# First attention stage of an eight-stage kernel: another order of its half blocks, its normalisations on GpSimd, and the softmax's division after the output projection

## The chip, the cores and the metric

The kernel runs on one core of one Trainium2 chip. The metric is the device time of one execution in microseconds; the times shown are medians of runs. The profile is of one execution.

## What is computed

The reference is a chain of eight residual stages on x of shape (16, 256, 128). Each stage is x + layernorm(f(layernorm(x))), with f an attention (L0a, L1a, L2a, L3a) or a feed-forward layer (L0f to L3f) in turn. Only the first one, L0a, is touched by the change:

```python
def _L0_attn_ref(x, wq, bq, wk, bk, wv, bv, wo, bo):
    ...
    Q = x @ wq + bq
    K = x @ wk + bk
    V = x @ wv + bv
    scores = jnp.einsum('bqk,bsk->bqs', Q, K) / scale
    ...
    mask = col <= row + 1
    scores = jnp.where(mask, jnp.asarray(-1000000000.0, scores.dtype), scores)
    attn = jax.nn.softmax(scores, axis=-1)
    out = jnp.einsum('bqs,bsk->bqk', attn, V)
    return out @ wo + bo
...
x = x + _layernorm(_L0_attn_ref(_layernorm(x, axis=-1), ...), axis=-1)
```

It has one head of width 128 and sequences of 256 rows.

## The kernel before

The whole of x (4096 rows of 128 numbers) lies in SBUF as `x_all`, 32 tiles of 128 rows. The stages run one after the other, each in a block of its own: every engine has a program written out by hand, and semaphores alone tie the engines together. An engine works strictly in the order of its program, so that order decides what waits for what. A stage begins when all engines have left the one before it.

The first attention, `attention0`, works on 8 blocks of 512 rows. A block n is four tiles of 128 rows, which are two sequences; in the code a half of a block is called b, one sequence. For one block it does this:

- DVE takes the statistics of the four tiles (`pre_statistics`, lines 166 and 170), POOL makes 1/sqrt(var + eps) of them (`pre_rstd`, lines 176 and 179), and DVE normalises the tiles (`pre_normalise`, line 188), one instruction of 128x128 a tile.
- PE transposes them (bank T, line 786) and ACT copies the transposed block to SBUF (`xnT`, line 861). PE multiplies by the three weights: banks A (queries), B (keys), V (values), lines 793 to 798. ACT adds the biases of queries and keys (lines 866, 868), DVE that of the values (line 904).
- For each half, PE makes the scores (banks S0 and S1, line 818), DVE scales and masks them in two instructions and takes the row maximum (lines 911, 913, 914), and ACT takes the exponent and adds up the rows (line 873).
- DVE divides: a reciprocal of the row sums (line 919) and two multiplications a half (line 922). PE transposes the probabilities into the same bank S (line 831), ACT copies them out (line 887), PE multiplies them with the values (bank O, line 839), ACT copies that (line 890), and PE multiplies by wo (`result`, bank Y, line 806).
- DVE adds the bias bo to all four tiles in one instruction (line 929) and takes the statistics of the result (`post_statistics`, lines 197 and 201), POOL makes 1/sqrt(var + eps) (`post_rstd`, lines 206 and 209), DVE normalises (`post_normalise`, line 217), and POOL adds the result to x (`add_to_x`, line 237).

Buffers that a block n shares with block n + 2 (x_normed, y_normed, xnT, qT, kT, v) are double; the banks T, A, B, V, O, Y, S0 and S1 and the tile `y` are single. The loop runs one block ahead with the projections and two blocks ahead with the first normalisation: the body of block n projects block n + 1 and normalises block n + 2, and makes the result of block n - 1. The body of a block begins on PE with both halves of its scores, on DVE with the masks of both halves.

Of the kernel before, what the change touches and what calls it, by code (L numbers as in the profile page):

```python
# [8 lines left out]
ALU = mybir.AluOpType  # L9
# [3 lines left out]
D = 128  # L13
# [741 lines left out]
def attention0(nc, core):  # L755
# [4 lines left out]
    with ExitStack() as ctx:  # L760
# [6 lines left out]
        nmax, total, inv = sb("neg_max", [128, 2, 2]), sb("total", [128, 2, 2]), sb("inv_total", [128, 2, 2])  # L767
# [6 lines left out]
        proj_full, q_done, k_done, v_done = sem("proj_full"), sem("q_done"), sem("k_done"), sem("v_done")  # L774
        s_full, soft_step, max_done, exp_done = sem("s_full"), sem("soft_step"), sem("max_done"), sem("exp_done")
        inv_done, p_done, pt_full, pT_done = sem("inv_done"), sem("p_done"), sem("pt_full"), sem("pT_done")
        o_full, oT_done, y_full, y_biased = sem("o_full"), sem("oT_done"), sem("y_full"), sem("y_biased")

        with nc.Block() as block:
            @block.tensor  # L780
            def _(pe):
                def pre_transpose(n, s):
                    pe.wait_ge(norms.xn_done, n + 1)
                    wait(pe, xnT_done, n)
                    for t in range(tiles):
                        ins = pe.transpose(by_tile(T)[:, t, :], norms.xn[:, s, t, :], core.ident[:, :])
                    ins.then_inc(xn_transposed, 1)

                def project(n, s):

                    pe.wait_ge(xnT_done, n + 1)
                    wait(pe, q_done, n)
                    pe.matmul(A[:, :], w["L0a_wq"][:, :], xnT[:, s, :], start=True, stop=True).then_inc(proj_full, 1)
                    wait(pe, k_done, n)
                    pe.matmul(B[:, :], w["L0a_wk"][:, :], xnT[:, s, :], start=True, stop=True).then_inc(proj_full, 1)
                    wait(pe, v_done, n)
                    for t in range(tiles):
                        ins = pe.matmul(by_tile(V)[:, t, :], xnT[:, s, t * 128:t * 128 + 128], w["L0a_wv"][:, :],
                                        start=True, stop=True)
                    ins.then_inc(proj_full, 1)  # L800

                def result(n):
                    pe.wait_ge(oT_done, n + 1)
                    wait(pe, y_biased, n)
# [5 lines left out]
                def body(n, s, first, last):  # L810
                    pe.wait_ge(q_done, n + 1)
                    pe.wait_ge(k_done, n + 1)
                    for b in range(2):
                        if not first:
                            pe.wait_ge(pT_done, 2 * n + b - 1)
                        for h in range(2):
                            at = b * SEQ + h * 128
                            ins = pe.matmul(by_half(S[b])[:, h, :], qT[:, s, at:at + 128],
                                            kT[:, s, b * SEQ:b * SEQ + SEQ], start=True, stop=True)
                        ins.then_inc(s_full, 1)  # L820
# [1402 lines left out]
```

## Time and profile before

| | |
|---|---|
| median of 3 runs | 2389.48 us |
| the three runs | 2390.96, 2359.31, 2389.48 us |
| the profiled execution | 2359.36 us |
| its span, first to last instruction | 2357.3 us |
| mean granted clock of TensorE over the span | 0.956 |
| first attention, first instruction of DVE to the last of POOL | 8.4 to 125.9 us |

The span is what the trace covers; 2.1 us of the execution's own time lie outside it. Rows of the trace give times in microseconds from the start of the span. PE is the matrix engine, PEld its weight loads, DVE the vector engine, ACT the scalar engine, POOL is GpSimd, SP issues the DMAs. A name such as L217 is a line of the kernel. A granted clock of 1.00 stands for TensorE's upper level, 2.4 GHz, and 0.5 for the lower one, 1.2 GHz.

### The profile page before, as it was taken

What the parts mean: (1) busy time and instruction counts of PE and PEld (TensorE: products, weight loads), DVE (VectorE), ACT (ScalarE), POOL (GpSimd) and SP (SyncE); (2) the same over time, 40 slices, a digit from 0 to 9 for tenths busy, and PEclk for the clock granted to TensorE, in tenths of its full rate; (3) what the DMA queues carried; (4) which work ended last, traced back from release to release, by engine and by line L of the source; (5) the groups of instructions that cost most, each with busy time, mean ns of one, the idle gap of its engine ahead of it and who ended that gap; (6) DMA issues with size and microseconds to landing.
All of it is one profiled execution on the core that took longest, in us unless ns stands there. A gap on an engine that the chain in (4) does not pass through costs nothing. (4 is left out here: it accounts for less than half of the span.)

```text
span 2357.3 us, 47802 instructions
## 1 busy us (share of the span) xinstructions
PE 2156.6 (91%) x18404; PEld 1296.6 (55%) x18404; DVE 1390.3 (59%) x3738; ACT 1094.1 (46%) x1779; POOL 705.0 (30%) x1410
## 2 busy tenths in 40 slices
PE   6787999999997999997799969999969999899998
PEld 4533777777775444443566644444436666444443
DVE  6964566666665555544688856777648888212111
ACT  3432445555554444442477753333316777433332
POOL 2233233333332001001667730010135775201000
PEclk9997899999999999999799989999978999999999
DMA  2001000000000000001433310000024333000000
GB/s 63 1 8 51 3 3 3 3 3 3 3 3 15 1 1 1 0 0 50 113 97 110 101 35 0 1 1 1 1 83 111 95 108 94 2 5 9 5 9 9
DMA packets 55765, 70.94 MB, mean 30 GB/s; under 512 B 8258, under 2 KB 43394, under 8 KB 55010
## 3 DMA queue, kind: packets, MB, share of 16 engines
q1 hardware_dynamic: 54708, 66.68, 9.9%
q8 instruction: 147, 2.41, 0.4%
q0 software_dynamic: 832, 1.21, 0.3%
q14 instruction: 78, 0.64, 0.1%
HBM read 52.88 MB, written 14.68 MB: 29 GB/s over the span
## 5 line engine op out<-in xcount | busy, mean ns | idle before, releaser
L1294 DVE TENSOR_REDUCE L3a_neg_max<-L3a_R 128x4 f32<-128x1024 f32 x128 | 154.6, 1219 | 31.9 <-PE L3a_R L1098 31.2
L1294 DVE TENSOR_REDUCE L2a_neg_max<-L2a_R 128x4 f32<-128x1024 f32 x128 | 154.6, 1219 | 31.9 <-PE L2a_R L1098 31.2
L379 PE MATMUL L1f_Y<-L1f_hidden,ffn_weights 128*128 128x512 f32 x320 | 162.2, 596 | 1.1 <-ACT L1f_cwT L599 1.1
L445 ACT ACTIVATE L2f_activated<-L2f_G,zero 128x512 f32<-128x512 f32 (+1 forms) x104 | 71.4, 687 | 188.0 <-PE L2f_C L370 172.4
L503 DVE TENSOR_TENSOR L1f_hidden<-L1f_C,L1f_activated 128x512 f32<-128x512 f32 x128 | 88.4, 691 | 117.9 <-ACT L1f_activated L445 116.9
L1185 ACT ACTIVATE L2a_expT<-L2a_R,zero 128x1024 f32<-128x1024 f32 x128 | 139.9, 1111 | 37.2 <-PE L2a_R L1110 37.1
L1185 ACT ACTIVATE L3a_expT<-L3a_R,zero 128x1024 f32<-128x1024 f32 x128 | 139.9, 1111 | 34.0 <-PE L3a_R L1110 33.9
L445 ACT ACTIVATE L1f_activated<-L1f_G,ffn_weights 128x512 f32<-128x512 f32 x128 | 87.9, 687 | 143.8 <-PE L1f_C L370 143.4
L495 DVE SCALAR_TENSOR_TENSOR L3f_hidden<-L3f_U,ffn_weights,L3f_activated 128x512 f32<-128x512 f32 x32 | 23.8, 746 | 214.5 <-ACT L3f_activated L445 214.3
L363 PE MATMUL L1f_G<-L1f_xnT,ffn_weights 128*128 128x512 f32 x280 | 143.1, 596 | 0.0
L1518 PE MATMUL L1a_G<-L1a_3R_R_and_4z_u,L1a_R_and_u 64*64 64x72 f32 (+1 forms) x3072 | 121.2, 222 | 19.2 <-DVE L1a_3R_R_and_4z_u L1763 18.8
L1518 PEld LDWEIGHTS L1a_G<-L1a_3R_R_and_4z_u,L1a_R_and_u 64*64 64x64 f32 x3072 | 104.1, 133 | 39.8 <-DVE L1a_3R_R_and_4z_u L1763 29.4
L1518 PE MATMUL L1a_G<-L1a_R_and_z 64*64 64x72 f32 x3072 | 123.0, 226 | 1.0 <-POOL L1a_R_and_z L1907 1.0
L348 PE MATMUL L3f_C<-L3f_hidden,ffn_weights 128*128 128x512 f32 x256 | 120.3, 592 | 0.0
L1518 PEld LDWEIGHTS L1a_G<-L1a_R_and_z 64*64 64x64 f32 x3072 | 105.0, 133 | 22.1 <-issue 15.2
L1660 ACT ACTIVATE L1a_R_and_u<-L1a_G 128x288 f32<-128x288 f32 x192 | 75.2, 409 | 73.8 <-PE L1a_G L1518 67.1
L379 PE MATMUL L2f_Y<-L2f_hidden,ffn_weights 128*128 128x512 f32 (+1 forms) x208 | 105.0, 599 | 0.0
L1760 DVE SCALAR_TENSOR_TENSOR L1a_3R_R_and_4z_u<-L1a_R_and_z,L1a_R_and_u 128x32 f32<-128x32 f32 x192 | 39.7, 207 | 107.6 <-ACT L1a_R_and_u L1660 102.2
L1903 POOL TENSOR_TENSOR L1a_z_and_u<-L1a_R_and_z,L1a_R_and_u 128x32 f32<-128x32 f32 x192 | 55.9, 291 | 147.1 <-ACT L1a_R_and_u L1660 145.7
L497 DVE TENSOR_TENSOR L2f_activated_up<-L2f_U,L2f_activated 128x512 f32<-128x512 f32 x96 | 66.2, 690 | 53.4 <-ACT L2f_activated L445 52.4
L363 PE MATMUL L2f_G<-L2f_xnT,ffn_weights 128*128 128x512 f32 (+1 forms) x182 | 93.7, 596 | 0.0
L365 PE MATMUL L2f_U<-L2f_xnT,ffn_weights 128*128 128x512 f32 (+1 forms) x182 | 92.9, 592 | 0.0
(482 smaller groups left out, 4892.3 us busy)
## 6 DMA issues: line engine op xcount, KB each, us to landing
L2a_q_stack<-L2a_scratch SPq DMA_DIRECT2D x32, 288.0 KB
L2a_k_stack<-L2a_scratch SPq DMA_DIRECT2D x96, 96.0 KB
L3a_q_stack<-L3a_scratch SPq DMA_DIRECT2D x32, 288.0 KB
L3a_k_stack<-L3a_scratch SPq DMA_DIRECT2D x96, 96.0 KB
L2a_scratch<-L2a_parts SPq DMA_DIRECT2D x32, 192.0 KB, 3.5
L3a_scratch<-L3a_parts SPq DMA_DIRECT2D x32, 192.0 KB, 3.5
ffn_weights<-in_L1f_w SPq DMA_DIRECT2D x2, 1024.0 KB, 6.7
ffn_weights<-in_L3f_h SPq DMA_DIRECT2D x2, 1024.0 KB, 8.1
```

What stands on the lines that cost most here:

```text
L348: ins = pe.matmul(gate_bank(s, k)[:, :], items[k].deep[j][0], hid[:, items[src].buffer, :], start=j == 0, stop=j == 3)
L363: ins = pe.matmul(G[b][0:it.rows, :], it.gate, xnT_of(n), start=True, stop=True)
L365: ins = pe.matmul(U[b][0:it.rows, :], it.up, xnT_of(n), start=True, stop=True)
L379: ins = pe.matmul(Y[:, :], w, hid[0:items[k].rows, items[k].buffer, :], start=j == 0, stop=j == len(down) - 1 and not more)
L445: eng.activation(out, gate_bank(s, k)[0:it.rows, :], it.func, bias=core.zero[0:it.rows, :] if it.bias is None else it.bias, scale=1.0 if i ...
L497: ins = dve.tensor_tensor(to, U[b][0:it.rows, :], a, ALU.mult)
L503: ins = dve.tensor_tensor(out, C[b][0:it.rows, :], a, ALU.mult)
L1185: eng.activation(P[:, j % 4, :, :, :], chunk[R.slot(step, n)][:, :].rearrange("p (h k t) -> p h k t", h=2, k=tiles), ACT.Exp, bias=core.ze ...
L1294: dve.tensor_reduce(nmax[:, n % 2, c // 4, c % 2, at:at + 4], src, AX.X, ALU.max, negate=True)\
L1518: ins = pe.matmul(gx[g][half(c), q, cols], left[half(c), p, 0:MARKS], right[half(c), p, cols], start=True, stop=True)
L1660: copy = lambda out, src, scale=1.0: eng.activation(out, src, ACT.Copy, scale=scale)
L1903: pool.tensor_tensor(a[:, unit(g), :], X[:, unit(g), MARKS:WIDE], S[:, unit(g), MARKS:WIDE], ALU.add)\
```

## The change

Only `attention0` is edited. Its parts are these:

- The order. PE's body of block n now goes by half blocks: the transposed probabilities of half 0, the result of block n - 1, the transposition of block n + 2, the values of block n + 1, the outputs of half 0, the scores of half 0 of block n + 1; then the same for half 1, with the queries and keys of block n + 2. DVE's body of block n handles the scores of block n + 1, and between its two halves the result of block n - 1. The first normalisation of a block is prepared three blocks ahead (block n + 3 in the body of block n).
- Both normalisations (`pre_normalise`, `post_normalise`) are issued by POOL. DVE keeps the statistics. POOL's body of block n is `finish(n - 1)` and then `prepare(n + 3)`.
- The division. The probabilities are left undivided; one reciprocal for a whole block (`invert`) is taken, and the four tiles of the result are scaled by it and biased, each by one `scalar_tensor_tensor` from bank Y, in place of one addition over all four.
- Semaphores follow: `proj_full` becomes three, `p_done` goes, the row sums are double buffered.

The diff, cut to its core:

```diff
@@ attention0, PE @@
                 def body(n, s, first, last):
-                    pe.wait_ge(q_done, n + 1)
-                    pe.wait_ge(k_done, n + 1)
-                    for b in range(2):
...
-                        ins.then_inc(s_full, 1)
+                    prob_transpose(n, 0)
                     if not first:
                         result(n - 1)
-                    pre_transpose(n + 1, 1 - s)
                     if not last:
-                        project(n + 1, 1 - s)
-                    pe.wait_ge(v_done, n + 1)
...
+                        pre_transpose(n + 2)
+                        values(n + 1)
+                    outputs(n, 0)
+                    if not last:
+                        scores_of(n + 1, 0)
+                    prob_transpose(n, 1)
+                    if n + 2 < count:
+                        queries_keys(n + 2)
+                    outputs(n, 1)
+                    if not last:
+                        scores_of(n + 1, 1)
@@ attention0, DVE @@
-                def probabilities(n, b):
-                    dve.wait_ge(exp_done, 2 * n + b + 1)
-                    dve.reciprocal(inv[:, b, :], total[:, b, :]).then_inc(inv_done, 1)
-                    dve.wait_ge(inv_done, 2 * n + b + 1)
-                    for h in range(2):
-                        ins = dve.tensor_scalar(prob[:, b, h, :], prob[:, b, h, :], inv[:, b, h:h + 1], None, ALU.mult)
-                    ins.then_inc(p_done, 1)
...
+                def invert(n):
+                    dve.wait_ge(exp_done, 2 * n + 2)
+                    dve.reciprocal(inv[:, n % 2, :, :], total[:, n % 2, :, :]).then_inc(inv_done, 1)
+
+                def scale_and_bias(n):
                     dve.wait_ge(y_full, n + 1)
+                    dve.wait_ge(inv_done, n + 1)
                     wait(dve, norms.yn_done, n)
-                    bias = w["L0a_bo"][:, :].rearrange("p (o f) -> p o f", o=1).to_broadcast([128, tiles, D])
-                    dve.tensor_tensor(y[:, :, :], by_tile(Y), bias, ALU.add).then_inc(y_biased, 1)
+                    for t in range(tiles):
+                        ins = dve.scalar_tensor_tensor(y[:, t, :], by_tile(Y)[:, t, :], inv[:, n % 2, t // 2, t % 2:t % 2 + 1],
+                                                       w["L0a_bo"][:, :], ALU.mult, ALU.add)
+                    ins.then_inc(y_scaled, 1)
+                    norms.post_statistics(dve, n, n % 2, y, y_scaled)
 
                 def body(n, s, first, last):
-                    scores_of(n, 0)
-                    scores_of(n, 1)
-                    if not first:
-                        add_bias(n - 1, 1 - s)
-                    probabilities(n, 0)
-                    probabilities(n, 1)
-                    if not first:
-                        norms.post_statistics(dve, n - 1, 1 - s, y, y_biased)
-                    if not last:
-                        copy_v(n + 1, 1 - s)
-                        norms.pre_statistics(dve, n + 2, s)
-                    if not first:
-                        norms.post_normalise(dve, n - 1, 1 - s, y)
-                    if not last:
-                        norms.pre_normalise(dve, n + 2, s, xn_transposed)
+                    if not last:
+                        copy_v(n + 1)
+                        scores_of(n + 1, 0)
+                    invert(n)
+                    if not first:
+                        scale_and_bias(n - 1)
+                    if not last:
+                        scores_of(n + 1, 1)
+                    if n + 3 <= count:
+                        statistics(n + 3)
@@ attention0, POOL @@
+                def prepare(n):
+                    norms.pre_rstd(pool, n, n % 2)
+                    wait(pool, xn_transposed, n - 1)
+                    norms.pre_normalise(pool, n, n % 2, None)
+
+                def finish(n):
+                    norms.post_rstd(pool, n, n % 2)
+                    norms.post_normalise(pool, n, n % 2, y)
+                    norms.add_to_x(pool, n, n % 2)
+
                 def body(n, s, first, last):
                     if not first:
-                        norms.post_rstd(pool, n - 1, 1 - s)
-                    if not last:
-                        norms.pre_rstd(pool, n + 2, s)
-                    if not first:
-                        norms.add_to_x(pool, n - 1, 1 - s)
+                        finish(n - 1)
+                    if n + 3 <= count:
+                        prepare(n + 3)
 
                 pool.sem_inc(norms.yn_free, 2)
-                norms.pre_rstd(pool, 0, 0)
-                norms.pre_rstd(pool, 1, 1)
+                for n in range(3):
+                    prepare(n)
                 blocks(pool, count, body)
-                norms.post_rstd(pool, count - 1, (count - 1) % 2)
-                norms.add_to_x(pool, count - 1, (count - 1) % 2)
+                finish(count - 1)
```

This is what stands in a row on PE before, one whole body of the loop. L818 makes the scores, L806 the result, L786 the transposition of the normalised block, L793 to L798 the projections, L831 transposes the probabilities, L839 makes the outputs; x4 is the number of instructions.

```order
L818 MATMUL L0a_S<-L0a_kT,L0a_qT 128x256 x4
L806 MATMUL L0a_Y<-attention_weights,L0a_oT 128x128 x4
L786 MATMUL L0a_T<-ident,L0a_x_normed 128x128 x4
L793 MATMUL L0a_A<-L0a_xnT,attention_weights 128x512
L795 MATMUL L0a_B<-L0a_xnT,attention_weights 128x512
L798 MATMUL L0a_V<-attention_weights,L0a_xnT 128x128 x4
L831 MATMUL L0a_S<-ident,L0a_prob 128x128 x8
L839 MATMUL L0a_O<-L0a_probT,L0a_v 128x256 x4
```

And this is one body on PE in the changed kernel, in its own line numbers: L819 transposes probabilities, L837 makes the result, L787 transposes the normalised block, L801 makes the values, L829 the outputs, L811 the scores, L793 and L795 queries and keys.

```order
L819 MATMUL L0a_S<-ident,L0a_prob 128x128 x4
L837 MATMUL L0a_Y<-attention_weights,L0a_oT 128x128 x4
L787 MATMUL L0a_T<-ident,L0a_x_normed 128x128 x4
L801 MATMUL L0a_V<-attention_weights,L0a_xnT 128x128 x4
L829 MATMUL L0a_O<-L0a_probT,L0a_v 128x256 x2
L811 MATMUL L0a_S<-L0a_kT,L0a_qT 128x256 x2
L819 MATMUL L0a_S<-ident,L0a_prob 128x128 x4
L793 MATMUL L0a_A<-L0a_xnT,attention_weights 128x512
L795 MATMUL L0a_B<-L0a_xnT,attention_weights 128x512
L829 MATMUL L0a_O<-L0a_probT,L0a_v 128x256 x2
L811 MATMUL L0a_S<-L0a_kT,L0a_qT 128x256 x2
```

The scores moved from the head of a body, ahead of the transposition of a later block (L786), to places behind it (L787); the result (L837) stands ahead of that transposition as before.

On DVE, this is the part of a body before that follows the masks of both halves: L929 adds the bias, L919 and L922 divide, L197 and L201 are statistics of the result, L166 and L170 of x, L217 and L188 the two normalisations.

```order
L929 TENSOR_TENSOR L0a_y<-L0a_Y,attention_weights 128x512
L919 RECIPROCAL L0a_inv_total<-L0a_total 128x2
L922 TENSOR_SCALAR L0a_prob<-L0a_prob,L0a_inv_total 128x256 x2
L919 RECIPROCAL L0a_inv_total<-L0a_total 128x2
L922 TENSOR_SCALAR L0a_prob<-L0a_prob,L0a_inv_total 128x256 x2
L197 BN_STATS L0a_post_stats<-L0a_y 128x6 x4
L201 BN_AGGR L0a_post_mean_var<-L0a_post_stats 128x2 x4
L904 TENSOR_TENSOR L0a_v<-L0a_V,attention_weights 128x512
L166 BN_STATS L0a_pre_stats<-x_all 128x6 x4
L170 BN_AGGR L0a_pre_mean_var<-L0a_pre_stats 128x2 x4
L217 TENSOR_SCALAR L0a_y_normed<-L0a_y,L0a_post_mean_var,L0a_post_rstd 128x128 x4
L188 TENSOR_SCALAR L0a_x_normed<-x_all,L0a_pre_mean_var,L0a_pre_rstd 128x128 x4
```

In the changed kernel a body on DVE is this, behind the bias of the values: L951 to L954 mask a half and take its maximum, L959 is the reciprocal, L968 scales and biases the result of the block before.

```order
L951 SCALAR_TENSOR_TENSOR L0a_scores<-L0a_S,attention_weights 128x512
L953 TENSOR_TENSOR L0a_scores<-L0a_scores,attention_weights 128x512
L954 TENSOR_REDUCE L0a_neg_max<-L0a_scores 128x2
L959 RECIPROCAL L0a_inv_total<-L0a_total 128x4
L968 SCALAR_TENSOR_TENSOR L0a_y<-L0a_Y,L0a_inv_total,attention_weights 128x128 x4
L197 BN_STATS L0a_post_stats<-L0a_y 128x6 x4
L201 BN_AGGR L0a_post_mean_var<-L0a_post_stats 128x2 x4
L951 SCALAR_TENSOR_TENSOR L0a_scores<-L0a_S,attention_weights 128x512
L953 TENSOR_TENSOR L0a_scores<-L0a_scores,attention_weights 128x512
L954 TENSOR_REDUCE L0a_neg_max<-L0a_scores 128x2
L166 BN_STATS L0a_pre_stats<-x_all 128x6 x4
L170 BN_AGGR L0a_pre_mean_var<-L0a_pre_stats 128x2 x4
```

The normalisations and the division of the probabilities left DVE, and the statistics of the result now stand between the masks of the two halves of a later block.

## Rows read from the trace of the kernel before

**Rows 1.** Busy time by engine, two steady blocks and the whole first attention; x counts instructions.
```profile
core 0: us, PE busy (x) PEld busy (x) DVE busy (x) ACT busy (x) POOL busy (x), PEclk, DMA share, GB/s
52.74:65.30 12.56, 9.60 (x51) 7.14 (x49) 11.88 (x39) 5.61 (x14) 3.67 (x6) 1.00 0.00 1
65.30:77.86 12.56, 9.42 (x49) 6.99 (x48) 11.87 (x39) 5.61 (x14) 3.67 (x6) 1.00 0.01 2
...
8.40:126.00 117.60, 83.56 (x388) 61.24 (x388) 96.13 (x316) 46.93 (x114) 30.60 (x42) 0.92 0.06 17
```
**Rows 2.** Timeline of DVE through one block: start, us, line, what, count, idle before.
```profile
67.29 2.05 DVE L188 TENSOR_SCALAR L0a_x_normed<-x_all,L0a_pre_mean_var,L0a_pre_rstd 128x128 f32<-128x128 f32 x4 [0.41 <-POOL L0a_pre_rstd L179]
...
71.31 0.68 DVE L911 SCALAR_TENSOR_TENSOR L0a_scores<-L0a_S,attention_weights 128x512 f32<-128x512 f32 x1
72.02 0.69 DVE L913 TENSOR_TENSOR L0a_scores<-L0a_scores,attention_weights 128x512 f32<-128x512 f32 x1
...
73.35 0.68 DVE L929 TENSOR_TENSOR L0a_y<-L0a_Y,attention_weights 128x512 f32<-128x512 f32 x1
73.95 0.15 DVE L919 RECIPROCAL L0a_inv_total<-L0a_total 128x2 f32<-128x2 f32 x1
74.14 0.61 DVE L922 TENSOR_SCALAR L0a_prob<-L0a_prob,L0a_inv_total 128x256 f32<-128x256 f32 x2
```
**Rows 3.** Waits through four steady blocks: us in total, times, longest.
```profile
POOL L0a_post_rstd L206 <- DVE L0a_post_mean_var L201: 33.0, 4, 8.3
...
PE L0a_T L786 <- DVE L0a_x_normed L188: 4.1, 4, 1.1
```
**Rows 4.** Timeline of the stage's end, from DVE's last bias to POOL's last addition.
```profile
120.03 0.69 DVE L929 TENSOR_TENSOR L0a_y<-L0a_Y,attention_weights 128x512 f32<-128x512 f32 x1 [3.15 <-PE L0a_Y L806]
120.75 0.87 DVE L197 BATCH_NORM_STATS2 L0a_post_stats<-L0a_y 128x6 f32<-128x128 f32 x4
...
122.12 0.20 POOL L206 TENSOR_TENSOR L0a_post_rstd<-L0a_post_mean_var,eps 128x4 f32<-128x4 f32 x1 [3.90 <-DVE L0a_post_mean_var L201]
122.39 1.02 POOL L209 TENSOR_TENSOR L0a_post_rstd<-L0a_post_rstd,minus_half 128x4 f32<-128x4 f32 x1
123.45 1.11 DVE L217 TENSOR_SCALAR L0a_y_normed<-L0a_y,L0a_post_mean_var,L0a_post_rstd 128x128 f32<-128x128 f32 x4 [1.41 <-POOL L0a_post_rstd L209]
124.64 1.26 POOL L237 TENSOR_TENSOR x_all<-x_all,L0a_y_normed 128x512 f32<-128x512 f32 x1 [1.23 <-DVE L0a_y_normed L217]
```
**Rows 5.** Groups of POOL's instructions by line: count, busy us, mean ns, idle before.
```profile
L188 POOL TENSOR_SCALAR L2a_x_normed<-x_all,L2a_pre_mean_var,L2a_pre_rstd 128x128 f32<-128x128 f32 x32 | 25.4, 797 | 0.0
```
**Rows 6.** Timeline of PE at the upper clock: transposition, scores, queries, keys, values.
```profile
32.66 0.60 PE L786 MATMUL L0a_T<-ident,L0a_x_normed 128*128 128x128 f32 x4
...
65.52 1.89 PE L818 MATMUL L0a_S<-L0a_kT,L0a_qT 128*128 128x256 f32 x8
...
70.74 1.13 PE L793 MATMUL L0a_A<-L0a_xnT,attention_weights 128*128 128x512 f32 x2 [0.69 <-ACT L0a_xnT L861]
...
71.70 1.02 PE L795 MATMUL L0a_B<-L0a_xnT,attention_weights 128*128 128x512 f32 x2
...
72.56 1.05 PE L798 MATMUL L0a_V<-attention_weights,L0a_xnT 128*128 128x128 f32 x8
```
**Rows 7.** Timeline of PE in its slower stretches: the stage's first blocks and its last.
```profile
12.35 1.12 PE L786 MATMUL L0a_T<-ident,L0a_x_normed 128*128 128x128 f32 x4 [12.35 <-DVE L0a_x_normed L188]
17.80 1.66 PE L798 MATMUL L0a_V<-attention_weights,L0a_xnT 128*128 128x128 f32 x8
112.59 1.94 PE L831 MATMUL L0a_S<-ident,L0a_prob 128*128 128x128 f32 x8 [4.85 <-DVE L0a_prob L922]
114.36 3.78 PE L839 MATMUL L0a_O<-L0a_probT,L0a_v 128*128 128x256 f32 x8
```
**Rows 8.** Busy time by engine from 106.9 to 118.2 us.
```profile
106.90:112.50 5.60, 0.66 (x4) 0.42 (x4) 5.43 (x12) 2.78 (x9) 0.00 (x0) 0.89 0.01 1
112.50:118.20 5.70, 5.56 (x16) 4.09 (x16) 2.90 (x15) 1.21 (x3) 2.46 (x3) 0.51 0.00 0
```
**Rows 9.** DVE's normalisation of a tile read from PSUM: ns min/median/max.
```profile
L217 DVE TENSOR_SCALAR L0f_y_normed<-L0f_T,L0f_post_mean_var,L0f_post_rstd x32: 397/402/411, 144.1 to 211.9; 128x128 f32<-128x128 f32 x32
```
**Rows 10.** Timeline of the stage's start: POOL's first instruction, DVE's second statistics.
```profile
9.84 0.19 POOL L176 TENSOR_TENSOR L0a_pre_rstd<-L0a_pre_mean_var,eps 128x4 f32<-128x4 f32 x1 [6.14 <-DVE L0a_pre_mean_var L170]
...
11.19 1.11 DVE L188 TENSOR_SCALAR L0a_x_normed<-x_all,L0a_pre_mean_var,L0a_pre_rstd 128x128 f32<-128x128 f32 x4 [1.43 <-POOL L0a_pre_rstd L179]
...
16.90 0.87 DVE L166 BATCH_NORM_STATS2 L0a_pre_stats<-x_all 128x6 f32<-128x128 f32 x4 [4.60 <-DMA x_all<-in_x]
...
18.27 0.20 POOL L176 TENSOR_TENSOR L0a_pre_rstd<-L0a_pre_mean_var,eps 128x4 f32<-128x4 f32 x1 [7.12 <-DVE L0a_pre_mean_var L170]
```
**Rows 11.** Third stage, POOL and DVE on the same two tiles: ns min/median/max.
```profile
L1903 POOL TENSOR_TENSOR L1a_z_and_u<-L1a_R_and_z,L1a_R_and_u x192: 245/260/472, 246.2 to 745.7; 128x32 f32<-128x32 f32 x192
L1763 DVE SCALAR_TENSOR_TENSOR L1a_3R_R_and_4z_u<-L1a_R_and_z,L1a_R_and_u x160: 409/475/481, 246.2 to 742.3; 128x256 f32<-128x256 f32 x160
```

More of the change, by code:

```diff
@@ L799, in project, with scores_of @@
                                         start=True, stop=True)
-                    ins.then_inc(proj_full, 1)
+                    ins.then_inc(v_full, 1)
+                def scores_of(n, b):
+                    pe.wait_ge(q_done, n + 1)
+                    pe.wait_ge(k_done, n + 1)
+                    wait(pe, pT_done, 2 * n + b - 1)
+                    for h in range(2):
+                        at = b * SEQ + h * 128
+                        ins = pe.matmul(by_half(S[b])[:, h, :], qT[:, n % 2, at:at + 128],
+                                        kT[:, n % 2, b * SEQ:b * SEQ + SEQ], start=True, stop=True)
+                    ins.then_inc(s_full, 1)
@@ new lines, in prob_transpose, with outputs @@
+                def prob_transpose(n, b):
+                    pe.wait_ge(exp_done, 2 * n + b + 1)
+                    for k in range(2):
+                        for h in range(2):
+                            ins = pe.transpose(S[b][:, k * SEQ + h * 128:k * SEQ + h * 128 + 128],
+                                               prob[:, b, h, k * 128:k * 128 + 128], core.ident[:, :])
+                    ins.then_inc(pt_full, 1)
+                def outputs(n, b):
+                    pe.wait_ge(pT_done, 2 * n + b + 1)
+                    if b == 0:
+                        pe.wait_ge(v_done, n + 1)
+                        wait(pe, oT_done, n)
+                    for k in range(2):
+                        ins = pe.matmul(by_half(O)[:, b, :], v[:, n % 2, 2 * b + k, :], probT[:, b, k, :],
+                                        start=k == 0, stop=k == 1)
+                    ins.then_inc(o_full, 1)
@@ L847, in _ @@
+                values(0)
+                pre_transpose(1)
+                for b in range(2):
+                    scores_of(0, b)
+                queries_keys(1)
                 blocks(pe, count, body)
@@ L948, in _ @@
                 for n in range(2):
-                    norms.pre_statistics(dve, n, n)
-                    norms.pre_normalise(dve, n, n, xn_transposed)
+                    statistics(n)
                 for signal, c in core.loaded(name):
                     dve.wait_ge(signal, c)
-                copy_v(0, 0)
+                copy_v(0)
+                for b in range(2):
+                    scores_of(0, b)
+                statistics(2)
                 blocks(dve, count, body)
-                add_bias(count - 1, (count - 1) % 2)
```

116 lines of the change are left out of this document (57 added, 59 removed).

## The prediction

> **What bounds the kernel now.** I read the busy time by engine in stretches first. In two steady blocks of the first attention DVE is busy 11.87 to 11.88 of 12.56 us, PE 9.4 to 9.6, ACT 5.6 and POOL 3.7 [rows 1]: DVE sets the pace. The whole stage runs from 8.4 to 125.9 us, the last being the end of POOL's last addition, 124.64 + 1.26 [rows 1, 4]; so the change can touch 117.5 us of a span of 2357.3. Then the timeline of DVE: the four normalisations of x took 2.05 us where the same form took 1.11 at the stage's start, behind a wait of 0.41 us for POOL [rows 2, 10]. Last the waits: POOL sits idle up to 8.3 us a block until DVE's statistics come, PE 1.1 us until DVE has normalised [rows 3]. All that argues for taking work off DVE. The rows on the orders of PE and DVE argue the other way, and they decide.
>
> **The new chain.** In the changed order PE's body of block n transposes block n + 2 before it makes the values of n + 1, the outputs of half 0 and the scores of half 0 of n + 1. That transposition needs block n + 2 normalised by POOL, which POOL does (`prepare(n + 2)`) in its body n - 1, behind `finish(n - 2)`. DVE's body n takes the scores of (n + 1, half 0) before it scales the result of n - 1 and takes its statistics. POOL's body n begins with `finish(n - 1)`, which needs those statistics, and only then comes `prepare(n + 3)`, which PE's next body waits for. So each block goes once around a ring in which nothing lies beside anything else: POOL finish and prepare, then PE from the transposition to the scores of half 0, then DVE from those scores to the statistics of an older result, then POOL again. Three blocks of preparation ahead don't open it, because the old block's finishing stands in front of each preparation. Before, the scores of block n stood ahead of PE's wait, and DVE did both normalisations itself.
>
> The ring's parts:
>
> - POOL. Statistics to the end of 1/sqrt took 122.12 to 123.41 us, 1.29, and 0.04 more to the next instruction [rows 4]: 1.33. A tile's normalisation has not been on POOL in this stage, but in the fifth stage POOL ran the very form, 128x128 with two column scalars, at 797 ns [rows 5]; four are 3.19. The addition is 1.26 plus 0.08 of handover (124.64 against 123.45 + 1.11) [rows 4]. Finish is 1.33 + 3.19 + 1.34 = 5.86, prepare 4.52, together 10.4 us.
> - DVE. Masking and maximum of a half take 2.04 us (71.31 to 73.35), the reciprocal with its own wait 0.19 (73.95 to 74.14) [rows 2]. Scaling four tiles of the result from PSUM isn't in the trace: from below, one addition over the whole bank took 0.72 to the next instruction; from above, four instructions at 402 ns, a tile from PSUM with two column scalars, are 1.61 [rows 4, 9]. I take 1.3, nearer the second, as it is the same tile and bank. The statistics to POOL's start are 1.37 (120.75 to 122.12) [rows 4]. Sum 4.9 us.
> - PE. Transposition of a block, values, half of the outputs, half of the scores. At the upper clock: 0.60 + 1.05 + 1.89/2 twice (outputs have the shape of scores), 3.5 us less some overlap at the joints [rows 6]. In the slow stretches the same are 1.12 + 1.66 + 3.78/2 twice = 6.6 us [rows 7]. PE's whole block is about 9.5 us of work [rows 1], so in a ring of some 20 us it stands idle for about 9 at a time, just ahead of this piece. The one idle time of that kind before is 4.85 us; the 5.7 us after it ran at a granted clock of 0.51, the lower level [rows 7, 8]. I take 5.8, nearly all of it at the lower level.
> - Three handovers, 0.1 us together.
>
> Sum: 10.4 + 4.9 + 5.8 + 0.1 = 21.2 us a block, against 12.56.
>
> **The stage, step by step.** POOL's first prepare runs from 9.84: 11.19 + 3.19 = 14.4. The second waits for x by DMA as before, starts at 18.27 and ends at 22.8 [rows 10]. PE transposes, makes the first scores by 24.4; DVE masks both halves to 28.5; the third statistics take 1.37 to POOL's start, as the second did (16.90 to 18.27) [rows 10], 29.9; the third prepare ends at 34.4. PE's 5.8 leads to 40.2, its rest of the body (0.60 + 2.0 + 0.95 + 0.95, at the upper clock [rows 6]) to 44.7; DVE's second half and statistics, 2.04 + 1.37, to 48.1; the fourth prepare ends at 52.6. From there five turns of the ring, 106.0, to 158.6. The tail: 5.8 + 4.9 + 0.1 to 169.4, when finishing block 5 starts. `scale_and_bias(n)` waits until POOL has normalised the result before, since `y` is single: the last three are strictly in turn, 4.52 on POOL, then 1.3 + 1.37 on DVE: 173.9, 176.6, 181.1, 183.8, and the last finish 5.86 more: 189.7 us. Before it was 125.9: the change adds 64 us. What it removes, 32 multiplications and the normalisations on DVE, lies in no part of this ring; nor does ACT, whose 5.6 us a block has room. The other stages keep their code.
>
> In the profiled execution's terms: 2359.4 + 64 = 2423 us. Of the three runs shown two lie near 2390 and one at 2359, a difference I can't read from one trace and can't put on either side of the change; I take their mean, 2379.9, as the base: **2444 us**. From the median shown, 2389.48, the changed kernel may land at 2423 or 2453.
>
> **Contention.** Outside this stage there are two forms on DVE and POOL that run at the same time on tiles in SBUF: POOL's took 245 to 472 ns, DVE's 409 to 481 [rows 11], so one can hold up the other by 0.07 to 0.23 us. In the ring only the mask of half 1 runs against POOL; bounds are 0 and its 0.69 us [rows 2], seven times, 0 to 5 us; I take 0, as POOL's form in rows 5 repeats without a wait, and keep the 5 in the range.
>
> The Trainium skill (SBUF — State Buffer, Who interferes with whom) says that a DVE instruction with two SBUF inputs and a GpSimd instruction that reads SBUF exclude each other for a whole instruction; by it the addition of the mask would stall POOL in full, and the sum would be 5 us higher. The spread in rows 11 agrees that they get in each other's way, by less than a whole instruction of that size.
>
> **Rivals.**
> 1. The ring turns, but PE keeps its upper clock: 3.5 less 0.2 in place of 5.8, 2.5 us in seven turns, 17 us less: +47, 2427 on the same base. For it: the waits of 1.1 us in most blocks of before left the clock at 1.00 [rows 1, 3]. Against: 9 us idle is twice the 4.85 that came before the 0.51.
> 2. The other side: the bound moves to POOL, with the rest beside it. If DVE's statistics of the old result were ready when POOL ends its prepare, a block would cost POOL's 10.4 us, 2.1 less than now. The third prepare still ends at 34.4; six more at 10.4 reach 97 at most, three finishes of 5.9 about 114: 12 us less than before, 2368. It decides at DVE: if the scaling of n - 1 could start before the scores of (n + 1, half 0). For it: DVE's sum a block falls from 11.9 to about 8.8 (2.04 twice, 0.6, 0.19, 1.3, 1.37 twice) [rows 2, 4], and occupancy leaves POOL the busiest. Against: the order in which DVE's rows stand. The Trainium skill (Perfetto Trace Analysis, Identifying the Most-Contended Engine) says to optimise the engine with the highest occupancy first; by it this change would gain, as the sums of this rival have it.
> 3. The change doesn't reach its aim at all: POOL's normalisation costs in this stage what DVE's did, 0.28 us a tile. Then the ring is 10.4 - 4.1 shorter in POOL's part, 17 us a block; still +30, 2410. The rows of 797 ns speak against it.
>
> **How the numbers follow.** The ring at the lower clock 0.74, rival 1 0.16, rival 2 0.05, rival 3 0.05. Bounds of the ring: PE 3.3 to 6.6 (seven turns, -17 to +6), the scaling 0.72 to 1.61 (eight times, -5 to +3), contention 0 to +5: +45 to +74 with two of them at an end together. On bases of 2359 to 2390 that is 2404 to 2464. Two per cent, 48 us, is about what a measurement of this kernel can tell from no change. The ring at the lower clock is beyond it but for a mixture of the two bases; rival 1 stands at the border, half on each side; rivals 2 and 3 are within. So slower 0.76, the same 0.23, faster 0.01.
>
> **What would show it.** Right: the stage ends near 190 us; the starts of `post_rstd` on POOL stand about 21 us apart; POOL waits for DVE's statistics of the result about 10 us a block, and PE's longest wait is the transposition's on POOL's normalised x, some 9 us, where it was 1.1 on DVE; the granted clock just after is near 0.5; DVE's normalisations are gone, POOL's take 0.8 us. Wrong: a period near 10.4 or 12.6, POOL never idle, or a scaling on DVE that starts before the scores of the half ahead of it.

## The result, and the profile after

The changed kernel takes 2417.37 us, the median of 4 runs (2415.70 to 2417.91), beside 2374.86 us for the kernel before in the same comparison (4 runs, 2359.31 to 2390.96): a ratio of 1.0208, with a 95% interval of 1.0142 to 1.0275. That is slower, at the border of what the measurement can tell. The two profiled executions are 2359.36 and 2417.09 us, 57.7 apart.

One thing must be known to read whole times here: the third stage, which the change doesn't touch, takes about 440 us in some executions and up to 471 in others, as much as lies between the runs of before near 2360 and those near 2390 us. The experiments are therefore compared by the end of the first stage, and the third stage is taken up by itself below.

The stages' windows of the changed kernel: two pieces of a turn and the whole first attention, with columns as in [rows 1].

```profile
core 0: us, PE busy (x) PEld busy (x) DVE busy (x) ACT busy (x) POOL busy (x), PEclk, DMA share, GB/s
84.30:93.40 9.10, 0.06 (x1) 0.00 (x0) 1.70 (x9) 1.57 (x5) 8.72 (x11) 0.66 0.00 1
93.40:98.70 5.30, 5.28 (x23) 4.84 (x24) 0.71 (x2) 0.60 (x1) 0.00 (x0) 0.62 0.00 0
98.70:103.30 4.60, 4.26 (x20) 2.81 (x18) 4.46 (x17) 3.04 (x8) 0.00 (x0) 1.00 0.00 0
...
8.40:185.00 176.60, 90.86 (x388) 70.65 (x388) 67.60 (x232) 46.06 (x114) 84.10 (x110) 0.77 0.04 12
```

Where three engines were busy side by side in [rows 1], one works at a time: POOL for 8.72 of 9.10 us, then PE for 5.28 of 5.30, then DVE for 4.46 of 4.60. DVE's load fell from 96.13 to 67.60 us over the stage, as the change meant, and the stage became 59.1 us longer.

The waits from 8 to 200 us after, with columns as in [rows 3]:

```profile
PE L0a_T L787 <- POOL L0a_x_normed L188: 73.9, 9, 14.6
DVE L0a_v L943 <- PE L0a_V L801: 69.2, 8, 10.3
POOL L0a_post_rstd L206 <- DVE L0a_post_mean_var L201: 62.2, 8, 10.0
```

Each of the three waits for the one before it, and together the lines close a circle. One turn of it on POOL, on PE and on DVE:

```profile
82.90 0.20 POOL L206 TENSOR_TENSOR L0a_post_rstd<-L0a_post_mean_var,eps 128x4 f32<-128x4 f32 x1 [9.90 <-DVE L0a_post_mean_var L201]
...
84.31 3.13 POOL L217 TENSOR_SCALAR L0a_y_normed<-L0a_y,L0a_post_mean_var,L0a_post_rstd 128x128 f32<-128x128 f32 x4
...
90.23 3.13 POOL L188 TENSOR_SCALAR L0a_x_normed<-x_all,L0a_pre_mean_var,L0a_pre_rstd 128x128 f32<-128x128 f32 x4 [0.18 <-POOL L0a_pre_rstd L179]
```

```profile
93.42 1.12 PE L787 MATMUL L0a_T<-ident,L0a_x_normed 128*128 128x128 f32 x4 [9.05 <-POOL L0a_x_normed L188]
94.33 1.92 PE L801 MATMUL L0a_V<-attention_weights,L0a_xnT 128*128 128x128 f32 x8
96.03 1.74 PE L829 MATMUL L0a_O<-L0a_probT,L0a_v 128*128 128x256 f32 x4
97.61 1.03 PE L811 MATMUL L0a_S<-L0a_kT,L0a_qT 128*128 128x256 f32 x4
```

```profile
98.68 0.69 DVE L951 SCALAR_TENSOR_TENSOR L0a_scores<-L0a_S,attention_weights 128x512 f32<-128x512 f32 x1 [1.71 <-PE L0a_S L811]
...
100.82 1.09 DVE L968 SCALAR_TENSOR_TENSOR L0a_y<-L0a_Y,L0a_inv_total,attention_weights 128x128 f32<-128x128 f32 x4
...
102.85 0.38 DVE L201 BATCH_NORM_AGGREGATE L0a_post_mean_var<-L0a_post_stats 128x2 f32<-128x6 f32 x4
```

POOL has the turn from 82.90 to 93.42 (10.52 us), PE to 98.68 (5.26), DVE to 103.32 (4.64), where POOL takes 1/sqrt again: 20.42 us. PE runs its first three pieces at nearly twice the durations of [rows 6], at a granted clock of 0.62, after 9.05 us of idleness; the scores at 97.61 are back at 1.03.

The stage's start and end, from two timelines, against [rows 10] and [rows 4]:

```profile
18.02 0.87 DVE L166 BATCH_NORM_STATS2 L0a_pre_stats<-x_all 128x6 f32<-128x128 f32 x4 [8.15 <-DMA x_all<-in_x]
...
176.60 1.13 DVE L968 SCALAR_TENSOR_TENSOR L0a_y<-L0a_Y,L0a_inv_total,attention_weights 128x128 f32<-128x128 f32 x4 [4.76 <-POOL L0a_y_normed L217]
...
183.76 1.26 POOL L237 TENSOR_TENSOR x_all<-x_all,L0a_y_normed 128x512 f32<-128x512 f32 x1
```

The last blocks are strictly in turn through the single `y` (the wait of 4.76 us), and the stage ends at 183.76 + 1.26 = 185.02 us, where it was 125.90.

### The profile page after: what moved, and what is told of

Read it like the earlier page. It is cut to its first block and busy times, and to the rows that moved or that the text cites. A ratio compares the mean times of both kernels' runs of the same rounds, so it can differ in the third digit from the quotient of the medians.

```text
span 2415.3 us, 47822 instructions
## 1 busy us (share of the span) xinstructions
PE 2163.4 (90%) x18404; PEld 1304.9 (54%) x18404; DVE 1362.6 (56%) x3654; ACT 1094.1 (45%) x1779; POOL 760.7 (31%) x1478
## 5 line engine op out<-in xcount | busy, mean ns | idle before, releaser
L1563 PE MATMUL L1a_G<-L1a_3R_R_and_4z_u,L1a_R_and_u 64*64 64x72 f32 (+1 forms) x3072 | 121.2, 222 | 19.2 <-DVE L1a_3R_R_and_4z_u L1808 18.7
```

The costliest lines, as they stand in the source:

```text
L1563: ins = pe.matmul(gx[g][half(c), q, cols], left[half(c), p, 0:MARKS], right[half(c), p, cols], start=True, stop=True)
```

## Experiments

The table has, for each kernel, a steady turn (from one start of `post_rstd` on POOL to the next) and the end of the first stage.

| kernel | turn, us | stage ends, us |
|---|---|---|
| before | 12.56 | 125.9 |
| changed | 20.4 | 185.0 |
| e1, POOL's order swapped | 17.5 to 18.7 | 171.0 |
| e2b, early statistics alone | 20.5 to 20.7 | 176.6 |
| e2, both | 10.4 to 11.9 | 125.6 |
| e3, normalisations back on DVE | 16.5 to 17.0 | 155.9 |
| e4, PE kept busy | 18.5 | 173.3 |
| e6, old order, normalisations on POOL | 15.9 to 17.2 | 154.1 |
| e5, old order, division moved | 11.8 | 121.2 |
| e7, e2 with its ends on DVE | 10.4 to 11.3 | 119.3 |
| e8, e5 with the result's normalisation on POOL | 11.6 to 11.9 | 118.8 |

**Cut the ring.** e1 prepares before it finishes. e2b takes the statistics for it at the head of DVE's body, with POOL as in the change. e2 does both.

```diff
@@ POOL (e1, e2) @@
-                    if not first:
-                        finish(n - 1)
                     if n + 3 <= count:
                         prepare(n + 3)
+                    if not first:
+                        finish(n - 1)
@@ DVE (e2, e2b) @@
                 def body(n, s, first, last):
+                    if n + 3 <= count:
+                        statistics(n + 3)
                     if not last:
                         copy_v(n + 1)
...
-                    if n + 3 <= count:
-                        statistics(n + 3)
```

> The changed kernel with one edit: POOL's body of block n makes prepare(n + 3) ahead of finish(n - 1). Theory (a ring of finish, prepare, transposition to first scores, masks to the result's statistics, one turn a block, 20.4 us in the changed kernel's trace): finish leaves the ring, 5.85 us less, but prepare now waits for the statistics of x, which DVE takes last in its body, 2.04 + 1.37 us behind the result's: prepare 4.7 + PE 5.3 + DVE 7.9 = 17.9 us a turn; the stage ends near 172 us instead of 185.0, the profiled execution 13 us under the changed kernel's 2417. Rival (POOL's load of 10.5 us a block is what costs, in whatever order): the same POOL work, so no change, 185 within 2 us. Rival (the preparation three blocks ahead already hides prepare, and the result's finishing alone is late): period falls to POOL's load, 10.5 us, end near 125.

> The changed kernel with DVE's statistics of x for block n + 3 at the head of its body and POOL's order as changed (finish, then prepare). Theory (ring): the statistics of x stand in no part of the ring, since finish holds POOL for 5.85 us after DVE's statistics of the result; nothing moves, the turn stays 20.45 us and the stage ends at 185, within 1 us. Rival (in the run with both edits the early statistics alone did it, the order on POOL nothing): the turn falls to 11 us, the end to 126.

> The changed kernel with two edits: POOL's body makes prepare(n + 3) ahead of finish(n - 1), and DVE takes the statistics of x for block n + 3 at the head of its body instead of at its end. Theory (ring): the preparation no longer hangs on anything of the same body; what is left of a ring spans two blocks (prepare 4.7, PE 3.4 to 5.3, DVE 4.6, finish 5.9 in turn, 18.6 to 20.5 us for two), so POOL's load decides: 10.5 to 11 us a turn, a granted clock of 1.00 in most of the stage. The first blocks are later than before (POOL normalises three blocks at 3.13 us ahead of the loop) and the last three finish in turn, so the stage ends at 120 to 130 us, as before (125.9); the execution 2353 to 2365 beside a run of before at 2360. Rival (POOL's normalisation or its port costs DVE or PE time as such): a period above 13 us, an end above 140.

e1 came as expected. On its POOL the wait is no longer for the statistics of the result but for those of x, which stand last in DVE's body:

```profile
99.84 0.20 POOL L176 TENSOR_TENSOR L0a_pre_rstd<-L0a_pre_mean_var,eps 128x4 f32<-128x4 f32 x1 [6.97 <-DVE L0a_pre_mean_var L170]
```

e2b kept the ring's 20.5 us a turn, as expected, but missed by 8.4 us at the stage's end. Its POOL timeline shows why: with the statistics there early, the fourth preparation follows the third at once, and the first finish starts at 53.52 us instead of 62.52. That is a gain of the start, made once.

```profile
33.93 0.20 POOL L176 TENSOR_TENSOR L0a_pre_rstd<-L0a_pre_mean_var,eps 128x4 f32<-128x4 f32 x1
...
53.52 0.20 POOL L206 TENSOR_TENSOR L0a_post_rstd<-L0a_post_mean_var,eps 128x4 f32<-128x4 f32 x1 [14.97 <-DVE L0a_post_mean_var L201]
```

Only the two together open the ring; then POOL waits for no other engine, and the turn halves. A turn of e2, from its windows:

```profile
63.82:74.24 10.42, 8.80 (x48) 6.91 (x48) 8.26 (x29) 5.48 (x15) 9.90 (x15) 1.00 0.00 0
```

All of the change's instructions are there, on the same engines; two orders are different, and the stage ends 59.4 us earlier. That shows the ring to be the cause. The next two turns took 11.9 and 11.1 us. In the longer one three of POOL's rows took 1.52 us for 1.03, 0.66 for 0.20 and 3.68 for 3.12, each while DVE added the mask (L953), and these make the whole difference. The first of them, from POOL's timeline and DVE's:

```profile
74.52 1.52 POOL L209 TENSOR_TENSOR L0a_post_rstd<-L0a_post_rstd,minus_half 128x4 f32<-128x4 f32 x1
```

```profile
74.46 0.69 DVE L953 TENSOR_TENSOR L0a_scores<-L0a_scores,attention_weights 128x512 f32<-128x512 f32 x1
```

The whole kernel measured 2362.05 us (10 runs), 0.9969 of before, with an interval of 0.9903 to 1.0034.

**What the ring's parts weigh.** e3 gives DVE both normalisations back at the end of its body and keeps the new order. e4 lets PE multiply while it waits.

```diff
@@ DVE (e3) @@
                     if n + 3 <= count:
                         statistics(n + 3)
+                    if not first:
+                        norms.post_normalise(dve, n - 1, 1 - s, y)
+                    if n + 3 <= count:
+                        norms.pre_normalise(dve, n + 3, 1 - s, xn_transposed)
@@ PE (e4) @@
                 def pre_transpose(n):
+                    if n >= 3:
+                        pe.wait_ge(xnT_done, n)
+                        for t in range(9):
+                            pe.matmul(T[:, :], w["L0a_wq"][:, :], xnT[:, (n - 1) % 2, :], start=True, stop=True)
                     pe.wait_ge(norms.xn_done, n + 1)
```

> The changed kernel with both normalisations back on DVE; the order by half blocks and the division after the projection stay. DVE's body ends with the statistics of block n + 3, the normalisation of the result of n - 1 and that of block n + 3; POOL's body is as before the change. Theory (the order makes the ring): the ring stays, without POOL's 6.3 us of normalising but with all of DVE's body in it: 2.14 + 1.13 + 1.28 + 2.04 + 1.29 + 1.1 + 0.4 + 2.05 = 11.4 on DVE and 3.4 to 5.3 on PE, 15 to 17 us a turn; the stage ends at 145 to 160 us, later than before (125.9). Rival (moving the normalisations to POOL does the harm, the order is harmless): DVE's load falls by the division's 1 us, about 11.5 us a turn, end near 118.

> The changed kernel with nine matmuls of 128x512 on PE, whose result is overwritten, ahead of the transposition of each of the blocks 3 to 8, so that PE doesn't idle while POOL prepares (9 us of idle, 0.86 us each at the upper clock, 7.7 us). The output is the reference's. Theory (the idle time costs the clock, and the clock lengthens the PE part of the ring, 5.27 us from the transposition to the first scores): that part falls to 3.3 to 3.5, the period from 20.45 to 18.6, the stage ends near 174 instead of 185.0; a granted clock of 1.00 just behind the transposition. Rival (the clock is off the path): end at 185. If the matmuls themselves run at the lower clock, 15 us, they become the path and the period is above 25.

Both came as expected. In e3 the ring is there without POOL's normalisations, and 16.5 to 17.0 us long: the new order by itself costs far more than the moved division saves (4.7 us in e5, below). In e4 PE's piece of the ring shrinks to the durations of the upper clock, here on its timeline, and takes 3.3 us (108.07 to 111.35) instead of 5.26:

```profile
98.85 7.89 PE L787 MATMUL L0a_T<-L0a_xnT,attention_weights 128*128 128x512 f32 x18
108.07 0.66 PE L791 MATMUL L0a_T<-ident,L0a_x_normed 128*128 128x128 f32 x4 [1.33 <-POOL L0a_x_normed L188]
108.56 1.06 PE L805 MATMUL L0a_V<-attention_weights,L0a_xnT 128*128 128x128 f32 x8
```

The turn is 1.9 us shorter, and the stage 11.7. So the clock makes two of the eight microseconds that a turn gained; matmuls whose result nobody reads give them back.

**The other two parts, alone in the old order.** e6 moves only the two normalisations to POOL, e5 only the division to the result.

```diff
@@ POOL (e6; DVE's two normalisations go) @@
                     if not first:
-                        norms.post_rstd(pool, n - 1, 1 - s)
+                        finish(n - 1)
                     if not last:
-                        norms.pre_rstd(pool, n + 2, s)
-                    if not first:
-                        norms.add_to_x(pool, n - 1, 1 - s)
+                        prepare(n + 2)
@@ DVE (e5) @@
-                    probabilities(n, 0)
-                    probabilities(n, 1)
+                    invert(n, s)
@@ PE (e5) @@
-                        pe.wait_ge(p_done, 2 * n + b + 1)
+                        pe.wait_ge(exp_done, 2 * n + b + 1)
```

> The kernel before with one part of the change: both normalisations on POOL (finish of n - 1, then prepare of n + 2); PE's and DVE's order and the division as before. Theory: finish ahead of prepare makes a ring here too, but one that spans two blocks, as the scores of block n stand ahead of the transposition: transposition, copy, projections 4.1, probabilities, outputs and scores 4.6, DVE 8.4, POOL 10.5, 27.6 us for two blocks; 13.8 us a turn against 12.56, the stage ends at 135 to 145 us. Rival (POOL's load bounds, 10.5 us a block, or DVE's, 9.2): a turn of 10.5 to 11, an end at 112 to 118. Rival (POOL's normalisation costs as much in the old order as in the new): an end near 185.

> The kernel before with one part of the change: the division moved from the probabilities to the rows of the result; order and engines as before. Theory (DVE's load sets the pace there): two reciprocals and four multiplications go, 1.44 us a block, one reciprocal (0.1 to 0.2) and 0.5 us of scaling come: 0.8 us less a block, a turn of 11.7 to 11.8 us, the stage ends at 119 to 120 us instead of 125.9. Rival (the four scalings cost what the multiplications did): no change, 125 to 127.

e6 missed: 15.9 to 17.2 us a turn, not 13.8, and an end at 154.1 us, not 135 to 145. The expectation had a ring that takes two blocks to close. It closes within one. On ACT, the copy of the transposed next block stands ahead of the exponents of this one (its timeline):

```profile
69.68 0.60 ACT L861 ACTIVATE L0a_xnT<-L0a_T 128x512 f32<-128x512 f32 x1 [7.19 <-PE L0a_T L786]
70.18 0.50 ACT L873 ACTIVATE L0a_prob<-L0a_scores,L0a_neg_max 128x256 f32<-128x256 f32 x1
```

So the exponents wait for POOL's normalisation by way of PE and ACT, DVE's statistics of the result stand behind the division that waits for the exponents, and POOL's next finish waits for those: 10.8 us of POOL and then 5.9 us of the others make the 16.7 us of this turn. e6's DVE also has to wait, before the statistics of x, for POOL's normalisation of the block before; the trace shows no idle time of that kind. The account is read from the trace; no run put the exponents first. e5 came within 1.2 us of its expectation and took 4.7 us off the stage. It measured 2361.45 us (10 runs), 0.9936 of before, interval 0.9885 to 0.9986.

**Towards a faster one.** e7 is e2 with the first three blocks' normalisation of x, and the last two of the result, on DVE. e8 is e5 with the normalisation of the result on POOL, behind both 1/sqrt.

```diff
@@ POOL (e8; DVE's post_normalise goes, but for the last block) @@
                         norms.pre_rstd(pool, n + 2, s)
                     if not first:
+                        norms.post_normalise(pool, n - 1, 1 - s, y)
                         norms.add_to_x(pool, n - 1, 1 - s)
@@ POOL and DVE (e7) @@
-                    norms.pre_normalise(pool, n, n % 2, None)
+                    if n > 2:
+                        norms.pre_normalise(pool, n, n % 2, None)
...
-                    norms.post_normalise(pool, n, n % 2, y)
+                    if n < count - 2:
+                        norms.post_normalise(pool, n, n % 2, y)
```

> The changed kernel with prepare ahead of finish on POOL and the early statistics, and beside it the first three normalisations of x and the last two of the result back on DVE, which idles there. Theory: the loop stays at POOL's load or PE's, 10.5 to 11 us a turn; the start loses the 3.1 us that POOL takes for each of three blocks against 1.1 on DVE, about 6 us, the end 2 us in each of the last two: the stage ends at 112 to 118 us, against 125.9 before and 185 in the changed kernel; the execution 8 to 14 us under before. Rival (the loop, not its ends, sets the end): 124 to 127.

> The order of before with the division moved, and of the two normalisations only the one of the result on POOL (the last block's stays on DVE); DVE still normalises x, so that nothing on PE's path waits for POOL's long work. Theory (a normalisation on POOL costs nothing where nothing on the ring waits for it): DVE loses 1.1 us a block of the division-only kernel's 11.8, the turn is 10.5 to 10.9, and with seven blocks the first stage ends at 113 to 115 us, against 121.2 there and 125.9 before. Rival (POOL's longer work holds up DVE through the single y, or both get in each other's way in SBUF): the turn stays 11.5 to 12, the stage ends at 119 to 123.

Both fell short of what was hoped, and both have the stage end about 7 us ahead of before: e7 measured 0.9943 of before (10 of 12 runs enter, interval 0.9886 to 0.9999), e8 2353.99 us, 0.9855 (7 runs, 0.9814 to 0.9897). Six of e8's seven lie at 2351.82 to 2356.01, against 2359.99 for the lowest of the runs of before beside them: some 7 us are the first stage, and the rest of its ratio is the third. Of the 6 us hoped for at the stage's start e7 got 4.8 (its first finish begins at 48.62 us, e2's at 53.40), and of the 4 at its end 2.7. For e8's turn the rival was right. Its timelines of DVE and of POOL show what ate the 1.1 us:

```profile
63.81 1.30 DVE L188 TENSOR_SCALAR L0a_x_normed<-x_all,L0a_pre_mean_var,L0a_pre_rstd 128x128 f32<-128x128 f32 x4 [1.40 <-POOL L0a_pre_rstd L179]
...
67.79 1.22 DVE L914 TENSOR_TENSOR L0a_scores<-L0a_scores,attention_weights 128x512 f32<-128x512 f32 x1
```

```profile
67.19 1.27 POOL L237 TENSOR_TENSOR x_all<-x_all,L0a_y_normed 128x512 f32<-128x512 f32 x1
```

The normalisation that left had covered POOL's 1/sqrt of x; DVE now waits 1.40 us for it, where it was 0.41 [rows 2]. And the mask's addition of the second half, 0.69 us elsewhere, took 1.22 beside POOL's addition to x. Against that, the normalisation of x took 1.30 us, where it was 2.05 beside that same addition of POOL in the kernel before [rows 2]. POOL's normalisation of the result took 3.34 to 3.68 us in place of 3.13 in the steady turns. The Trainium skill (SBUF — State Buffer, Who interferes with whom) has DVE instructions with two SBUF inputs and GpSimd's reads exclude each other; the trace agrees that one holds up the other, here by 0.53 us.

**The third stage.** e9 is the changed kernel again. e10 and e11 are the kernel before with idle work on POOL.

The stage's length is taken here from the first to the last start of the normalisation of its result. In the fourteen traces it is 440 to 443 us in eight, 471 in four (e3, e4, e8, e11), 453.6 in e5 and 458.9 in e7. What is left of the span beside this and the first stage is 1787 to 1794 us in all fourteen, so these two stages make the differences between whole times. Of the kernel before only a run at 2359 us was traced; that its runs near 2390 have the long third stage is inferred.

```diff
@@ POOL (e10: idle(0, 56) after the last addition; e11: in each body) @@
+                def idle(at, k):
+                    for i in range(at, at + k):
+                        pool.tensor_tensor(pad[:, i, :], core.eps[:, 0:tiles], core.half[:, 0:tiles], ALU.pow)
...
                         norms.post_rstd(pool, n - 1, 1 - s)
+                        idle(8 * (n - 1), 8)
                     if not last:
                         norms.pre_rstd(pool, n + 2, s)
```

> The changed kernel once more, unaltered, beside runs of the kernel before in the same rounds. Theory (the difference between 2359 and 2390 us lies in the third stage and falls on any kernel): of some ten executions several are near 2447 (2416 plus 31), the rest near 2417, the median of the ratio is 1.02 to 1.03. Rival (the changed first stage leaves the third in its short state for good): all lie within 3 us of 2417, and the ratio to the mean of before is 1.015 to 1.02. In both the first stage ends at 185.0.

> The kernel before with 56 small instructions more on POOL (128x4, 1.02 us each, written to a scratch tile) after its last addition of the first attention: the stage ends some 57 us later, with no block of it slowed. Theory (a first stage that ends 57 to 59 us later leaves the third stage in its short state, whatever made it late): all executions lie within 5 us of 2417. Rival (the late end has nothing to do with it): they fall on two levels as those of before do, near 2417 and, more often, near 2448.

> The kernel before with eight such instructions on POOL in each body of the first attention, between 1/sqrt of the result and 1/sqrt of x, which DVE's normalisation of x waits for: each of seven turns is longer by 7.5 to 8.5 us, with TensorE idle for some 9 us in it, and the stage ends at 178 to 185 us, much as in the changed kernel. Theory (TensorE's idle times in the first stage put the third in its short state): all executions lie within 5 us of one level, 2411 to 2418. Rival (they don't): two levels, 31 us apart, the upper one more often.

e9: all six executions at 2415.84 to 2418.57, as the four before, and a ratio of 1.012 (1.008 to 1.016), since ten of the eleven runs of before beside it were at their upper level; its stage ended at 186.4. e10: the first stage ended at 181.2 us; one execution at 2414.40, four at 2442 to 2446, one far off at 2892.91 that tells nothing. e11: all six at 2438.10 to 2441.38, with the stage ending at 173.0 us, short of the 178 to 185 expected (a turn of 19.9 us, with PE idle for 7.2 ahead of the transposition, not 9). The rows of the last normalisation of the third stage (min/median/max ns, then its first and last start) for the changed kernel and for e11:

```profile
L217 DVE TENSOR_SCALAR L1a_y_normed<-L1a_y,L1a_post_mean_var,L1a_post_rstd x32: 341/632/653, 370.8 to 814.0; 128x128 f32<-128x128 f32 x32
```

```profile
L217 DVE TENSOR_SCALAR L1a_y_normed<-L1a_y,L1a_post_mean_var,L1a_post_rstd x32: 342/633/648, 363.8 to 834.6; 128x128 f32<-128x128 f32 x32
```

From first to last start it is 443.2 us in the one and 470.8 in the other. Both theories fall: neither a late end of the first stage nor PE's idleness in it puts the third at its short length.

## Why the prediction was right, and where it wasn't

- **The ring.** It turned as drawn, in the order drawn, and e2 shows that it is the cause. POOL 10.52 us against 10.4, DVE 4.64 against 4.9, PE 5.26 against 5.8.
- **DVE's scaling** was taken at 1.3 us and is 1.09 (100.82), four instructions of 338 ns; that is nearly all of DVE's difference.
- **PE's clock.** The low level after 9.05 us of idleness came (a granted clock of 0.62 over the piece), but not for "nearly all" of the piece: the scores were back at 1.03 us.
- **The start.** Its second preparation was put at 18.27 us and came at 19.39, since x landed later (18.02 against 16.90); the third ended at 35.7 against 34.4. By the fourth the sum was met again (52.7 against 52.6); then five turns of 20.4 in place of 21.2 took 4 us off, and the tail 0.8: the stage ended at 185.0, not 189.7, +59.1 where the sum had +64.
- **Contention** was taken at 0, and none shows: POOL's 68 normalisations have a mean of 797 ns, as in [rows 5]. But the case wasn't put to the test: the mask of half 1 (103.84 to 104.53) is through before POOL's normalisation begins (104.73), and beside it runs only 1/sqrt, which keeps its 1.03 us. Where mask and POOL do meet, in e2 and e8, one of them loses 0.2 to 0.6 us each time.
- **The base is the step that failed.** "I take their mean, 2379.9, as the base" assumed that the two levels of before would fall on the changed kernel alike. They didn't: ten of ten executions stand on the lower one (443.2 us in the third stage of the two traced). Of the 27 us between 2444 and 2417, 20.5 are this, 4.9 the stage, and a net 1.4 all the rest, in which the third stage is 3.3 us longer.
- **Rivals.** By the time alone, two of them (2427 and 2410) come nearer to 2417 than the forecast; only the trace tells them apart. The upper clock was wrong here, though e4 shows that it can be had, at 1.9 us a turn. POOL as the bound is what e2 is, and not the change: 10.4 us a turn came out as that rival had it, but the stage gained 0.3 us and not 12: at its start POOL still waits 7.52 and 2.56 us for DVE, two turns are longer, and the last three finishes stay in turn, 7.2 us apart. Cheap normalisations on POOL were wrong at 797 ns. The Trainium skill (Perfetto Trace Analysis, Identifying the Most-Contended Engine) has the engine with the highest occupancy optimised first. This trace disagrees for the change, which took 28.5 us of work off the busiest engine; e5, which took 6.4 off it (89.74 us busy) in the old order, ended the stage 4.7 us earlier.

What stays open is why the third stage's length hangs on the program before it. The kernel before stood at its lower level in 20 of 62 runs, the changed one in 10 of 10, e11 in 0 of 6. In the same rounds as e9's six it was 1 of 11 for the kernel before, in those of e11 6 of 11.

## What to carry to other kernels

Before work is moved off the busiest engine, follow one block through every engine's order and ask of each wait what stands ahead of the instruction that releases it: where that path comes back to its start within one block, its whole length is the time of a block, however idle the engines are. To prepare further ahead opens nothing as long as an old block's finishing stands in front of the preparation. And when runs of a kernel lie on two levels, find the stage that makes them before a base is chosen, and compare changes by their own stage.

## What was not expected of the hardware

The third stage has no fixed length, with the same instructions. In the changed kernel its window shows a granted clock of 0.97, in e8's profiled execution (2385.24 us) one of 0.90, with DVE, ACT and POOL about equally busy and PE 31 us longer. Between them lie e5 (453.6 us, a granted clock of 0.94) and e7 (458.9 us, 0.93).

```profile
370.00:814.00 444.00, 417.24 (x8629) 337.33 (x8621) 272.30 (x781) 223.39 (x479) 162.97 (x441) 0.97 0.01 3
```

```profile
310.00:781.00 471.00, 448.05 (x8617) 360.71 (x8609) 272.68 (x780) 223.38 (x479) 161.20 (x441) 0.90 0.01 3
```

The length changes from one execution of a kernel to the next, yet the odds depend on the code of a stage that ends some 190 us before: the short one came in none of six runs of e11 and in ten of ten of the changed kernel.
